# Attention and experts on one core: the output projection moved ahead of the first half's sums, and a late part of the norm moved on VectorE

## The chip, the cores and the metric

One NeuronCore of a Trainium2 chip runs the whole program. The metric is device time in microseconds (us) for one execution, as a median over runs. The engines are TensorE (matrix products and transposes), VectorE, ScalarE, GpSimd and SyncE, each with a queue of its own that runs in order; they meet only at semaphores. In the profile they are PE (PEld is its weight load, which overlaps), DVE, ACT, POOL and SP.

## What is computed

The input is 32 sequences of 256 tokens by 128 features. Each token is normalised once (`xn`); the result is the input plus an attention block of `xn` plus a mixture of eight experts of `xn`. Cut to what matters here:

```python
def _L0_attn_ref(target, w_qkv, w_proj, b_proj, ln_gamma, ln_beta):
    qkv = target @ w_qkv                       # 16 heads of 8
    ...
    scores = jnp.einsum('bhqd,bhkd->bhqk', q, k) * (1.0 / np.sqrt(HD))
    scores = scores * causal - (1.0 - causal) * NEG
    attn = jax.nn.softmax(scores, axis=-1)
    out = jnp.einsum('bhqk,bhkd->bhqd', attn, v)
    proj = out.transpose(0, 2, 1, 3).reshape(b, t, d) @ w_proj + b_proj
    x = proj + resid
    mu = jnp.mean(x, axis=-1, keepdims=True)
    var = jnp.var(x, axis=-1, keepdims=True)
    return (x - mu) * jax.lax.rsqrt(var + EPS) * ln_gamma + ln_beta
...
x = x + _L0_attn_ref(xn, ...) + _L0_ffn_ref(xn, ...)
```

## The kernel before

The program has three parts: normalising and routing (to about 100 us of the span), the attention loop (to about 577 us), and the expert tiles with the final sum. The change lies in the attention loop.

The loop takes one sequence a step, and each sequence passes through five stages in five successive steps: PROJECT (q and k), MAXIMA (largest score of each row), SOFT (scores, exponentials, first half of the weighted sums), FINISH (second half, division, output projection, norm) and LAST (the norm's last part). So 36 steps, 0 to 35; a step works on up to five sequences. The first four and the last six are written out, the 26 between run as a loop of two steps a turn.

The order of the work in a step is one list written by hand, `USES`. Each entry is a use of a PSUM buffer (`maxA`, `maxB`, `misc`, `head`, `wide0`, `wide1`), a name, and the stage that it belongs to. Every engine walks the same list and does its share of each entry, so the list sets the order on all queues, and also the order in which the uses of one buffer follow each other. Before a use TensorE waits until the previous use of that buffer has been emptied by its reader.

The entries that the prediction speaks of:

- `m0` to `m11` are the maxima, alternating between `maxA` and `maxB`. TensorE makes masked scores (L1068, L1072), and VectorE reduces them (L873). All of them go into `shift`; `shift` as an entry is TensorE's transpose of it (L1119), which waits for `m10` and `m11` to be reduced. ScalarE copies it (`shift_T`, L626), and SyncE writes it by four DMAs into rows of `q_diag` (L435), which the next step's `s0` waits for.
- `s0` to `s5` are scores of 1024 columns (L1054, L1058) in `wide0` and `wide1`; ScalarE makes exponentials (L630) into `probs`, GpSimd masks them (L537). `s2` and `s5` are masked over 1024 columns, the others over 512.
- `o0` and `o1` (L1089) are the weighted sums of the first and the second half of the heads, in `head`; `o0` follows in the same step and needs the masks of s0 to s2, `o1` stands early in the next step and needs all six. ScalarE copies both (L662).
- `oT0`, `oT1`, `onT` are transposes; VectorE divides (L880, L882), ScalarE copies `onT` (`o_nT`, L626).
- `proj` is the output projection (L1134), in `head`. VectorE's `add_and_measure` reads it: L898 adds, L901 and L905 measure, L907 adds a constant to the variance. GpSimd then raises it to a power (L567).
- `last` on VectorE (two L913, two L920) applies the norm of the previous step's sequence. It hangs on no buffer; `LAST_AFTER` names the entry behind which it stands.
- `qk` (L1096) and `v` (L1103) are products in `misc`.

On GpSimd's queue a step also holds two sendings of a tile to the experts' slots (two small copies and two indirect DMAs, L528, each), and two additions behind `s0` (L546, L548). SyncE's queue takes, in this order, the second half of q and k for the maxima (`load_half`, L396, L397, awaited by `m6`), the store of the new q and k (L419), the first half of the next (awaited by `m0`), and the four DMAs of `shift_T`.

Of the kernel before, what the change touches and what calls it, by code (L numbers as in the profile page):

```python
# [17 lines left out]
def attention_and_moe(nc, x, w_qkv, w_proj, b_proj, gamma, beta, w_router, w1, b1, w2, b2, out):  # L18
# [23 lines left out]
    with ctx:  # L42
        def sb(name, shape, dt=F32):
            return ctx.enter_context(nc.sbuf_tensor(name, shape, dt))

        def sem(name):
# [42 lines left out]
        shift = sb("shift", [P, QT, J, G])  # L89
# [147 lines left out]
        PROJECT, MAXIMA, SOFT, FINISH, LAST = range(5)  # L237
# [7 lines left out]
            ("maxA", "m6", MAXIMA), ("maxB", "m7", MAXIMA), ("wide0", "s2", SOFT),  # L245
            ("misc", "oT1", FINISH), ("maxA", "m8", MAXIMA), ("maxB", "m9", MAXIMA),
            ("head", "onT", FINISH), ("wide1", "s3", SOFT), ("maxA", "m10", MAXIMA),
            ("wide0", "s4", SOFT), ("maxB", "m11", MAXIMA), ("head", "o0", SOFT),
            ("misc", "shift", MAXIMA), ("wide1", "s5", SOFT), ("head", "proj", FINISH),
        ]  # L250

        LAST_AFTER, COPY_AFTER, SUM_AFTER, SEND_AFTER = "shift", "m8", "s0", ("m0", "s2")

        SCORES = [(0, (0,)), (0, (1,)), (1, (0, 1)), (0, (2,)), (0, (3,)), (1, (2, 3))]

# [977 lines left out]
```

## Time and profile before

| | |
|---|---|
| median of 3 runs | 863.75 us (862.82 to 864.38) |
| the profiled execution, its own time | 863.08 us |
| its span, first to last instruction | 861.3 us |
| TensorE matmul busy | 702.8 us (82%) |
| VectorE busy | 667.5 us (78%) |
| ScalarE busy | 553.5 us (64%) |
| GpSimd busy | 551.5 us (64%) |
| mean granted TensorE clock | 0.938 (1.00 in the loop) |

The page's shares of busy time are means over three very different parts. For this change the stretch from about 133 to 517 us matters, where each step looks like the one before it. There the timeline of one step, read for each engine beside the others, shows who waits for whom. The starts in a timeline are recorded; the ends of matmuls are modelled, so two matmuls can overlap by some 0.16 us.

### The profile page before, as it was taken

The numbers are of one execution on the slowest core, as the hardware profiler recorded it, in microseconds if no ns is written. First come the engines' busy times: TensorE is split into PE (matmuls) and PEld (weight loads), VectorE is DVE, ScalarE is ACT, GpSimd is POOL, SyncE is SP. The second block draws the span as 40 slices with busy tenths as digits, with TensorE's granted clock in tenths as the row PEclk, the third lists the DMA queues.
The fourth block names the chain that finished last, engine by engine and source line by source line (L and its number), as shares of the span: only waits on it lengthen the run. The fifth ranks groups of instructions, "written<-read, shape, count | busy, mean of one in ns | idle before, by whom it ended". The sixth has DMA issues, their size and how long they took to land. (4 is left out here: it accounts for less than half of the span.)

```text
span 861.3 us, 26078 instructions
## 1 busy us (share of the span) xinstructions
PE 702.8 (82%) x7698; PEld 524.5 (61%) x7700; DVE 667.5 (78%) x1570; ACT 553.5 (64%) x1125; POOL 551.5 (64%) x724
## 2 busy tenths in 40 slices
PE   0554399999999999999999998738999999999900
PEld 0332256666666666666666665427888898888800
DVE  5858868888888888888898888665777777777645
ACT  0571066767676767676767666627989999999800
POOL 6410067777877878787878777743666776667710
PEclk9986799999999999999999999967999999999955
DMA  8913132323232232323232323221332333323189
GB/s 260 397 8 123 32 98 76 111 76 109 89 98 89 96 105 83 105 80 105 80 104 80 106 80 125 69 80 50 87 84 81 85 83 83 86 78 85 55 259 335
DMA packets 107092, 92.85 MB, mean 108 GB/s; under 512 B 16554, under 2 KB 89394, under 8 KB 107060
## 3 DMA queue, kind: packets, MB, share of 16 engines
q1 hardware_dynamic: 89300, 69.82, 26.1%
q0 software_dynamic: 8704, 17.97, 6.5%
q10 hardware_dynamic: 9056, 4.66, 1.9%
q8 instruction: 17, 0.28, 0.1%
q14 instruction: 15, 0.12, 0.0%
HBM read 43.63 MB, written 48.51 MB: 107 GB/s over the span
## 5 line engine op out<-in xcount | busy, mean ns | idle before, releaser
L578 POOL DMA_INDIRECT parts_dram<-o_T,dest x144 | 161.0, 1118 | 84.1 <-issue 48.7
L630 ACT ACTIVATE probs<-wide 128x1024 f32<-128x1024 f32 x192 | 188.9, 1018 | 32.8 <-PE wide L1058 16.1
L528 POOL DMA_INDIRECT x_slots<-send,send_i x128 | 128.2, 1001 | 71.7 <-POOL send_i L523 40.9
L537 POOL TENSOR_SCALAR_AFFINE_SELECT probs<-probs 128x512 f32<-128x512 f32 (+1 forms) x192 | 146.4, 787 | 26.3 <-ACT probs L630 25.7
L873 DVE TENSOR_REDUCE shift<-bank_maxA 128x2 f32<-128x512 f32 (+1 forms) x192 | 131.9, 687 | 11.4 <-PE bank_maxA L1072 7.8
L873 DVE TENSOR_REDUCE shift<-bank_maxB 128x2 f32<-128x512 f32 (+1 forms) x192 | 131.4, 685 | 4.9 <-PE bank_maxB L1072 0.8
L687 ACT ACTIVATE probs<-wide,b_all 128x256 f32<-128x256 f32 x288 | 121.5, 478 | 15.7 <-PE wide L1202 9.2
L1089 PE MATMUL bank_head<-probs,v_aug 128*32 128x256 f32 (+1 forms) x2048 | 98.1, 333 | 23.0 <-POOL probs L537 23.0
L1202 PE MATMUL wide<-lgT,xnT_all 128*128 128x256 f16 x864 | 109.3, 277 | 3.0 <-DVE lgT L973 3.0
L960 DVE TENSOR_TENSOR probs<-probs 128x512 f16<-128x512 f32 x144 | 99.7, 692 | 4.9 <-ACT probs L693 1.1
L1068 PE MATMUL bank_maxA<-k_cat,q_diag 128*128 128x128 f16 (+1 forms) x512 | 75.8, 251 | 28.5 <-DVE shift L873 17.9
L1089 PEld LDWEIGHTS bank_head<-probs,v_aug 128*32 128x32 f32 x2048 | 59.0, 110 | 63.9 <-POOL probs L537 22.1
L1202 PEld LDWEIGHTS wide<-lgT,xnT_all 128*128 x864 | 78.9, 99 | 15.5 <-issue 4.1
L662 ACT ACTIVATE o_T<-bank_head 128x512 f32<-128x512 f32 x64 | 38.2, 597 | 67.3 <-PE bank_head L1089 67.3
L1054 PE MATMUL wide<-q_diag,k_cat 128*128 128x512 f16 x256 | 77.4, 386 | 0.0
L1068 PE MATMUL bank_maxB<-k_cat,q_diag 128*128 128x256 f16 (+1 forms) x512 | 75.4, 250 | 0.5 <-DVE shift L873 0.2
L1068 PEld LDWEIGHTS bank_maxA<-k_cat,q_diag 128*128 128x128 f16 x512 | 38.6, 99 | 51.1 <-DVE shift L873 27.0
L1068 PEld LDWEIGHTS bank_maxB<-k_cat,q_diag 128*128 128x128 f16 x512 | 42.4, 99 | 31.3 <-DVE shift L873 11.8
L1072 PE MATMUL bank_maxA<-mask,ident 128*128 128x256 f16 (+1 forms) x192 | 60.2, 314 | 0.0
L1072 PE MATMUL bank_maxB<-mask,ident 128*128 128x256 f16 (+1 forms) x192 | 60.1, 313 | 0.0
L1193 PE MATMUL bank_maxB<-xnT_all,probs 128*128 x864 | 55.1, 219 | 0.3 <-DVE probs L960 0.3
L1193 PE MATMUL bank_head<-xnT_all,probs 128*128 x864 | 55.1, 219 | 0.0
(172 smaller groups left out, 1313.8 us busy)
## 6 DMA issues: line engine op xcount, KB each, us to landing
qk_rows<-split SPq DMA_DIRECT2D x32, 512.0 KB, 3.2
x_slots<-fill SPq DMA_DIRECT2D x16, 585.0 KB, 9.0
fill<-x_slots SPq DMA_DIRECT2D x72, 130.0 KB
q_diag<-qk_rows SPq DMA_DIRECT2D x256, 32.0 KB
k_cat<-qk_rows SPq DMA_DIRECT2D x64, 128.0 KB
xn_all<-parts_dram SPq DMA_DIRECT2D x8, 1024.0 KB, 11.8
out<-x_all ACTq DMA_DIRECT2D x8, 512.0 KB, 9.6
parts_dram<-o_T,dest POOLq DMA_INDIRECT x144
```

Of the source, the lines that this page charges most:

```text
L528: pool.indirect_dma_start(out=x_slots, out_offset=bass.IndirectOffsetOnAxis(ap=send_i[:, u, c:c + 1], axis=0), in_=send[:, u, c, :], in_of ...
L537: pool.affine_select(out=part, in_=part, compare_op=ALU.is_ge, fill=0.0, base=0, pattern=[[0, n], [1, P]], channel_multiplier=-1).then_inc ...
L578: pool.indirect_dma_start(out=parts_dram, out_offset=bass.IndirectOffsetOnAxis(ap=dest[:, of, t:t + 1].bitcast(U32), axis=0), in_=y[:, of ...
L630: act.activation(probs[:, u, :], ps[:, :], ACT.Exp, scale=SCALE).then_inc(empty, 1)
L687: act.activation(hT[:, par, c, :], wide[par][:, S * c:S * (c + 1)], ACT.Gelu, bias=b1_all[:, bass.ds(e, 1), c:c + 1].rearrange("p a b -> p ...
L873: V.tensor_reduce(dst, ps[:, :].rearrange("p (j k) -> p j k", j=nh), axis=AX.X, op=ALU.max, negate=True).then_inc(empty, 1)
L960: V.tensor_tensor(hT_parts[:, par, 1, cs, :], hT[:, par, cs, :], hT_parts[:, par, 0, cs, :], ALU.subtract).then_inc(h_parts_ready, 1)
L1068: M(ps[:, keys * n_:keys * (n_ + 1)], q_diag[:, 1 - par, g, j, P * qt:P * (qt + 1)], k_cat[:, 1 - par, g, 0:keys], start=(n_ == 0), stop=F ...
L1072: M(dst, ident16[:, :], mask16[:, :].rearrange("p (o k) -> p o k", o=1).to_broadcast([P, nh, P]), start=False, stop=True, skip_group_check ...
L1089: last = M(dst, v_aug[:, of, kt, J * g + j, :], p_, start=(kt == 0), stop=(kt == 1), skip_group_check=True)
L1193: last = M(results[:, D * t:D * (t + 1)], hT_parts[:, par, hp, c, P * t:P * (t + 1)], w2_parts[:, wp_, bass.ds(e_2, 1), c, :].rearrange("p ...
L1202: last = M(wide[par][:, S * c:S * (c + 1)], w1_parts[:, wp_, bass.ds(e_1, 1), P * c:P * (c + 1)].rearrange("p a d -> p (a d)"), xgT[:, par ...
```

## The change

Two edits of the list, and nothing else. `proj` moves from the end of the step to the place behind `s4`, ahead of `m11`; `s5` moves ahead of `o0`; so the end of a step is s4, proj, m11, s5, o0, shift, where it was s4, m11, o0, shift, s5, proj. `LAST_AFTER` goes from `shift` to `m3`, so that VectorE runs `last` between the reductions of m3 and m4.

```diff
             ("head", "onT", FINISH), ("wide1", "s3", SOFT), ("maxA", "m10", MAXIMA),
-            ("wide0", "s4", SOFT), ("maxB", "m11", MAXIMA), ("head", "o0", SOFT),
-            ("misc", "shift", MAXIMA), ("wide1", "s5", SOFT), ("head", "proj", FINISH),
+            ("wide0", "s4", SOFT), ("head", "proj", FINISH), ("maxB", "m11", MAXIMA),
+            ("wide1", "s5", SOFT), ("head", "o0", SOFT), ("misc", "shift", MAXIMA),
         ]
 
-        LAST_AFTER, COPY_AFTER, SUM_AFTER, SEND_AFTER = "shift", "m8", "s0", ("m0", "s2")
+        LAST_AFTER, COPY_AFTER, SUM_AFTER, SEND_AFTER = "m3", "m8", "s0", ("m0", "s2")
```

The order of the uses of `head` changes with it: o1, onT, proj, o0 and no longer o1, onT, o0, proj. So o0 now waits for VectorE to read the projection (L898), and the projection no longer waits for o0's copy. On ScalarE the exponential of s5 stands ahead of the copies of o0 and shift_T.

## Rows read from the trace of the kernel before

**Rows 1.** Waits of 200 to 500 us: who waited for whom; total, times, longest.

```profile
DVE x L898 <- PE bank_head L1134: 26.0, 22, 1.2
...
PE bank_head L1089 <- POOL probs L537: 9.6, 21, 0.5
```

**Rows 2.** Timeline of TensorE, one step: start, us, engine, operation, idle before and releaser.

```profile
303.56 1.51 PE L1089 MATMUL bank_head<-probs,v_aug 128*32 128x256 f32 x32 [0.29 <-POOL probs L537]
...
306.63 0.59 PE L1054 MATMUL wide<-q_diag,k_cat 128*128 128x512 f16 x2
...
308.69 0.38 PE L1068 MATMUL bank_maxB<-k_cat,q_diag 128*128 128x256 f16 x2
...
312.67 1.51 PE L1089 MATMUL bank_head<-probs,v_aug 128*32 128x256 f32 x32
314.10 0.39 PE L1119 MATMUL bank_misc<-ident,shift 128*16 128x128 f32 x2
314.33 0.59 PE L1058 MATMUL wide<-q_diag,k_cat 128*128 128x512 f16 x2
314.89 0.71 PE L1134 MATMUL bank_head<-wp,o_nT 128*128 128x128 f32 x4
315.44 0.39 PE L1068 MATMUL bank_maxA<-k_cat,q_diag 128*128 128x128 f16 x4
...
317.70 1.51 PE L1089 MATMUL bank_head<-probs,v_aug 128*32 128x256 f32 x32 [0.47 <-POOL probs L537]
```

**Rows 3.** Timeline of GpSimd, the same step.

```profile
308.42 0.64 POOL L537 TENSOR_SCALAR_AFFINE_SELECT probs<-probs 128x512 f32<-128x512 f32 x1 [0.67 <-ACT probs L630]
...
310.39 1.67 POOL L537 TENSOR_SCALAR_AFFINE_SELECT probs<-probs 128x512 f32<-128x512 f32 x2
...
314.41 0.97 POOL L528 DMA_INDIRECT x_slots<-send,send_i  x1 [0.31 <-issue]
315.39 2.26 POOL L537 TENSOR_SCALAR_AFFINE_SELECT probs<-probs 128x512 f32<-128x512 f32 x3
```

**Rows 4.** Timeline of GpSimd, the first and the last L567 of 27 (26 steps).

```profile
133.60 0.72 POOL L567 TENSOR_TENSOR rstd<-mv,half 128x2 f32<-128x2 f32 x1
...
501.99 0.72 POOL L567 TENSOR_TENSOR rstd<-mv,half 128x2 f32<-128x2 f32 x1
```

**Rows 5.** Timeline of ScalarE, the exponential of s2 in that step.

```profile
309.65 1.03 ACT L630 ACTIVATE probs<-wide 128x1024 f32<-128x1024 f32 x1 [0.46 <-PE wide L1058]
```

**Rows 6.** Timeline of VectorE, that step: maxima m2 and m3, last, add_and_measure, next m0.

```profile
305.54 0.69 DVE L873 TENSOR_REDUCE shift<-bank_maxA 128x2 f32<-128x512 f32 x1
306.15 0.68 DVE L873 TENSOR_REDUCE shift<-bank_maxB 128x4 f32<-128x512 f32 x1
...
313.38 0.61 DVE L913 SCALAR_TENSOR_TENSOR y<-x,mv,gamma_bc 128x128 f32<-128x128 f32 x2
313.90 0.61 DVE L920 SCALAR_TENSOR_TENSOR x_all<-y,rstd,x_all 128x128 f32 x2
315.73 0.42 DVE L898 TENSOR_TENSOR x<-bank_head,xpb 128x256 f32<-128x256 f32 x1 [1.21 <-PE bank_head L1134]
...
317.06 0.63 DVE L907 TENSOR_SCALAR mv<-mv 128x2 f32<-128x2 f32 x1
317.60 0.68 DVE L873 TENSOR_REDUCE shift<-bank_maxA 128x4 f32<-128x512 f32 x1
```

**Rows 7.** Timeline of VectorE, L907 of the last sequence, with GpSimd idle.

```profile
574.35 0.17 DVE L907 TENSOR_SCALAR mv<-mv 128x2 f32<-128x2 f32 x1
```

**Rows 8.** Timeline of SyncE's queue, that step: issues of shift_T and of k_cat.

```profile
315.16 2.44 SPq L435 DMA_DIRECT2D q_diag<-shift_T  x4
...
319.55 0.43 SPq L397 DMA_DIRECT2D k_cat<-qk_rows  x1
```

**Rows 9.** Timelines of VectorE and GpSimd in the expert part.

```profile
701.09 0.43 DVE L958 CAST probs<-probs 128x512 f16<-128x512 f32 x1
...
700.59 1.29 POOL L578 DMA_INDIRECT parts_dram<-o_T,dest  x1 [0.30 <-issue]
```

## The prediction, made before the result was known

> **What bounds the kernel now.** I first asked which engine the attention loop waits for. The waits of the stretch 200 to 500 us show one wait of TensorE with a price that comes back each step: o1 (the second half's sums, L1089) waits for GpSimd's masks (L537), 21 times, 9.6 us [rows 1]. Two other waits lie where this change works: VectorE's first operation of the norm (L898) waits 1.2 us a step for the output projection [rows 1], and the projection itself, on TensorE, waits for o0's copy: s5 starts 0.23 us behind the shifts and needs 0.43 to issue, so TensorE is free at 314.76 and issues the projection at 314.89 [rows 2]. VectorE's wait costs nothing unless something waits for VectorE next.
>
> Next I closed the loop with the timelines of one step. On TensorE o1 starts at 303.56, s0 at 306.63 and the next o1 at 317.70: 14.14 us [rows 2]. GpSimd masks s0 from 308.42, then makes the two sums, masks s1 and s2 from 310.39, sends a tile (last descriptor job at 314.41, 0.97 us), and masks s3, s4, s5 from 315.39 to 317.65 without a gap; o1 starts 0.05 us later [rows 2, 3]. So the step's length is a closed chain: 3.07 us on TensorE from o1 to s0, then 1.79 us through the exponential to the mask of s0 (308.42 - 306.63), then 9.23 us of GpSimd's queue (317.65 - 308.42), then 0.05: 14.14. Neither the projection, nor the shifts, nor VectorE's norm is a member. Over the loop, GpSimd's power operation L567 (one a step) runs from 133.60 to 501.99 in 26 steps, 14.17 each [rows 4].
>
> What lies close behind the chain: the mask of s2 runs behind that of s1. The pair starts at 310.39 and ends at 312.06. A short mask takes 0.64 us alone (s0's), and 0.61 where the next overlaps its end; so s2's, the longer one, starts at 311.00. Its exponential ends at 310.68 (309.65 + 1.03) [rows 3, 5], and GpSimd starts a mask 0.1 to 0.2 us after such an end. So s2 has some 0.2 us of slack, no more. ScalarE was idle 0.46 us before that exponential, waiting for TensorE's s2 [rows 5]: s2 has no slack ahead of it.
>
> **The change, part by part.** It adds no instruction and no DMA; it reorders three engines.
>
> *VectorE's last part behind m3.* It is two operations L913 and two L920: they start at 313.38 and 313.90, 0.60 us for each pair, so 1.19 us with the usual overlap of 0.08 us [rows 6]. Before, they lie wholly in the wait of 1.2 us for the projection [rows 1]: they cost nothing. After, they stand between the maxima m3 and m4, where VectorE is busy: m2 starts at 305.54, m3 at 306.15, 0.61 us apart [rows 6], and m2 can't start earlier, because TensorE issues it behind o1, which GpSimd holds. So m4's reduction starts at 306.76 + 1.19 = 307.95 and m5's at 308.55, ending 309.24. TensorE's m7 uses the buffer that m5's reduction frees, so it starts at 309.30 and not at 308.69 [rows 2]: 0.61 us late. s2 follows m7 on TensorE, so its exponential starts at 309.65 + 0.61 = 310.26 and ends at 311.29. The mask of s2 starts 0.13 us later at 311.42, not at 311.00: +0.42 us. From there to o1 GpSimd's queue has no gap of its own that would absorb it (copies, two descriptor jobs, three masks). So **+0.42 us a step**, with ends of 0.3 and 0.6 for the slack that I took.
>
> *Projection ahead of m11, s5 and o0.* It needs o_nT's copy, which ScalarE makes before s3's exponential. With VectorE 1.1 us behind, TensorE reaches onT, s3 and s4 some 0.68 us later; s4 has issued at 312.92 and not at 312.24 (0.43 ahead of o0's start [rows 2], m11 between), and then it is the projection's turn. The copy, 0.68 us late too, ends at 312.31, in time. So its wait goes: 0.13 us of real idle time on TensorE, worth nothing, since TensorE waits longer at o1. In exchange VectorE's add_and_measure now stands ahead of m11's reduction. From the projection's issue to L898 it takes 0.84 us (314.89 to 315.73) [rows 2, 6], so L898 starts at 313.76 and ends 0.42 later; from L898 to the next reduction there are 1.87 us (to 317.60) [rows 6]. But 0.47 of these 1.87 are a collision: L907 (128 by 2 numbers) takes 0.63 us when it meets the masks and 0.17 where GpSimd is idle [rows 6, 7]. After, it comes at 315.09, inside a descriptor job, so I take 0.17: m11's reduction runs from 315.17 to 315.86.
>
> Next, the shifts wait for m11's reduction. o0 gets its buffer when L898 ends (314.18) and issues for 1.43 us (312.67 to 314.10) [rows 2], to 315.68; TensorE starts the shifts at 315.92, a new wait of 0.24 us. Queued behind them are m0, m1, qk and o1. The shifts take 0.23 us; m0 to qk take 1.79 us to qk's modelled end (317.70 less the wait of 0.47, less 315.44) [rows 2], and 0.16 less to the point where the next matmul could issue. So o1 is possible at 317.78 to 317.94, and some 0.2 later at the loop's jump, every second step. Against the start at 303.56 that is 14.2 to 14.6, while GpSimd gives 14.14 + 0.42 = 14.56. VectorE's new chain is just hidden. If L907 costs the full 0.63 us, it is 14.7 to 15.0 and binds.
>
> *The shifts, SyncE's queue.* The copy shift_T now follows the shifts at about 316.43. SyncE's four loads take 2.44 us from 316.86, and load_half for the second half follows: its last issue (k_cat) ends 4.82 us after the queue's start (319.55 + 0.43 - 315.16) [rows 8], at 321.68. m6 comes 0.43 us ahead of m7, that is 4.70 us after o1 [rows 2]: before, at 322.40, 2.4 us behind that issue, without a wait; after, 5.13 behind an o1 at 318.12, at 323.25, only 1.6 us behind it. No row shows when these loads land, so the bounds are nothing and 0.8 us less the 0.18 that m6 could be late before m7 notices. I take nothing, and keep the other end for the range.
>
> *s5 earlier.* s5's exponential now runs before o0's copy. It comes some 0.6 us earlier after o1 and buys nothing: the three masks already follow the descriptor job back to back [rows 3].
>
> *Collision of VectorE and GpSimd, weighed against a rule.* The row shows that VectorE isn't held by a descriptor job: a cast of 0.43 us at 701.09 lies inside one that took 1.29 us [rows 9], and keeps its time. So L907's 0.17 stands and the job may become 0.1 us longer. The Trainium skill, SBUF — State Buffer, section "Who interferes with whom", says that VectorE in a two-port mode and GpSimd exclude each other, and that the one that issues second blocks fully. By that rule, with the job as first owner, L907 would be held to the job's end and perhaps to the end of the masks; the cast shows otherwise, but no run here shows L907 itself in that place.
>
> **The sum.** The steps with the last part and all maxima are 4 to 31; in step 32 m6 waits for a DMA anyway, so of the 28 chains I count 27. 27 x 0.42 = 11.3 us. The profiled execution took 863.08 us (span 861.3), which becomes 874.4. The median of the runs is 863.75, 0.67 above it: 875.1.
>
> **The rivals.**
> - *VectorE's chain or SyncE's loads bind* (m11's reduction is ready late, TensorE stands at the shifts or m6 at its load). Speaks for it: covers of 0.1 to 0.3 us. Against: L907's 0.17. Price: 14.80 on average, +0.65 x 27 = 17.5: 881.
> - *VectorE is caught behind GpSimd.* L907 starts 0.7 us before the masks of s3 to s5, the last part ends 0.47 us before the mask of s0. If L907 starts behind the first mask, it is held to the last one's end, as it is now (317.06 in masks that end at 317.65) [rows 3, 6]; m11, the shifts, m0, m1, qk and o1 follow from there, some +2.8 us a step: about 940. It decides from 0.7 us of further delay.
> - *No change.* The mask of s2 has the slack that I deny it (0.6 us and not 0.2), and everything else stays hidden: 864.
> - *Faster.* The stall at o1 ends by s5's exponential, not by GpSimd's queue; then s5's earlier place takes 0.3 to 0.46 us a step away: 854. It decides if the masks had gaps before s5; the rows show a block of 2.26 us without one [rows 3].
> - *The change doesn't do what it says*: were VectorE's last part not delayed by m3 but run in a gap, only the no-change case would remain. The reductions m2 and m3 follow each other without one [rows 6], so the delay is there in any case.
>
> **How the numbers follow.** Forecast 0.62, own range 870 to 879 (0.3 to 0.6 a step). VectorE or SyncE binding 0.16. Caught behind GpSimd 0.06. No change 0.07. Faster 0.09. About 0.2% (1.7 us) is what a measurement of this kernel can tell from no change. The range of 868 to 884 takes in the first two cases (0.78) and the near edge of the others. Slower 0.84, within 0.07, faster 0.09.
>
> **What would show it.** In the profile after: steps of 14.5 to 14.6 us by L567; GpSimd's masks of s3 to s5 still in one block and o1 still behind them; L913 between the second and third reduction after o1; s2's exponential about 0.6 us later after o1 and GpSimd idle before the mask of s2; L907 at 0.17 us; TensorE waiting at the shifts for VectorE by 0.2 to 0.3 us. Wrong would be: L907 still at 0.6 us, m6 waiting for k_cat, or a step of 14.15 us with s2's mask back to back behind s1's.

## The result, and the profile after

| | before | after |
|---|---|---|
| median | 864.12 us (862.82 to 868.13) | 887.5 us (885.67 to 888.57) |
| ratio after to before | | 1.0259 (95% interval 1.024 to 1.0277) |
| the profiled execution, its span | 861.3 us | 885.1 us |
| mean granted TensorE clock | 0.938 (1.00 in the loop) | 0.938 (1.00 in the loop) |

The forecast was slower, 875.1 us. It is slower, and by twice as much: +23.4 and not +11.3 us, above the range of 868 to 884.

**Where the time went.** GpSimd's power operation, once a step, in the kernel after; start, length, operation:

```profile
133.73 0.72 POOL L567 TENSOR_TENSOR rstd<-mv,half 128x2 f32<-128x2 f32 x1
...
524.13 0.72 POOL L567 TENSOR_TENSOR rstd<-mv,half 128x2 f32<-128x2 f32 x1
```

(524.13 - 133.73) / 26 = 15.02 us a step, against 14.17 [rows 4]: +0.85 x 26 = 22.0 of the 23.8 us by which the span grew. The rest lies outside these 26 steps, nearly all of it behind them. The engines do no more than before: in this stretch TensorE is busy 356.7 us (356.4 before), GpSimd 290.5 (290.8), and VectorE even less, 305.9 and not 320.6. The 22 us are waits.

Waits of the kernel after, 200 to 500 us: who waited for whom; total, times, longest:

```profile
PE bank_maxA L1068 <- DMA k_cat<-qk_rows: 17.3, 20, 1.2
PE bank_head L1089 <- POOL probs L537: 3.5, 10, 0.3
```

The first line is new. TensorE's m6 waits in each step, 0.87 us on average, until the second half of q and k has landed. The wait that carried the prediction's chain, o1 for GpSimd's masks, is down from 9.6 us in 21 steps [rows 1] to 3.5 in 10. The page's chain that ended last names the same place:

```profile
PE 52%; SPq 14%; DMA 14%; DVE 8%; issue 7%; ACT 3%; DVEq 1%; ACTq 0%; POOLq 0%; POOL 0%
```

GpSimd has no share in it; SyncE's queue and the transfers have 28%, of which 3 are a load of the last part (`xn_all`) and not of the loop. The parts of that chain, from the timelines of TensorE and of SyncE after:

```profile
311.94 0.38 PE L1119 MATMUL bank_misc<-ident,shift 128*16 128x128 f32 x2
...
314.34 1.51 PE L1089 MATMUL bank_head<-probs,v_aug 128*32 128x256 f32 x32
...
320.33 0.39 PE L1068 MATMUL bank_maxA<-k_cat,q_diag 128*128 128x128 f16 x4 [1.14 <-DMA k_cat<-qk_rows]
...
327.22 0.38 PE L1119 MATMUL bank_misc<-ident,shift 128*16 128x128 f32 x2
```

```profile
312.80 2.43 SPq L435 DMA_DIRECT2D q_diag<-shift_T  x4
315.80 1.72 SPq L396 DMA_DIRECT2D q_diag<-qk_rows  x4
317.56 0.44 SPq L397 DMA_DIRECT2D k_cat<-qk_rows  x1
...
328.08 2.44 SPq L435 DMA_DIRECT2D q_diag<-shift_T  x4
```

From the shifts to SyncE's first issue 0.86 us (312.80 - 311.94), from there to the end of k_cat's issue 5.20 (318.00), to m6 2.33, from m6 to the next shifts 6.89: 15.28 us. That is the whole step; the chain is closed. In every second step SyncE goes from the shift loads to the q loads in 2.62 us instead of 3.00 (its loop holds two steps, and the jump lies there). Over the 26 steps those with the jump take 14.91 to 15.40 us, 15.16 on average, and the others 14.66 to 15.27, 14.90 on average.

What the prediction named as signs, in VectorE's and then GpSimd's timeline after:

```profile
316.93 0.68 DVE L873 TENSOR_REDUCE shift<-bank_maxB 128x4 f32<-128x512 f32 x1
317.52 0.60 DVE L913 SCALAR_TENSOR_TENSOR y<-x,mv,gamma_bc 128x128 f32<-128x128 f32 x2
318.05 0.61 DVE L920 SCALAR_TENSOR_TENSOR x_all<-y,rstd,x_all 128x128 f32 x2
318.57 0.68 DVE L873 TENSOR_REDUCE shift<-bank_maxA 128x2 f32<-128x512 f32 x1
...
326.34 0.18 DVE L907 TENSOR_SCALAR mv<-mv 128x2 f32<-128x2 f32 x1
```

```profile
322.89 1.09 POOL L537 TENSOR_SCALAR_AFFINE_SELECT probs<-probs 128x1024 f32<-128x1024 f32 x1 [1.10 <-ACT probs L630]
...
326.32 0.97 POOL L528 DMA_INDIRECT x_slots<-send,send_i  x1 [0.30 <-issue]
327.31 2.26 POOL L537 TENSOR_SCALAR_AFFINE_SELECT probs<-probs 128x512 f32<-128x512 f32 x3
```

`last` stands between two reductions, L907 takes 0.18 us, the three masks are one block as in [rows 3]. But GpSimd is idle 1.10 us before the mask of s2, and not some 0.4: s2 follows m6 on TensorE, and m6 is late by more than `last` makes it.

**When m6 starts sets the step.** This table is read from TensorE's and SyncE's timelines, one step a row: the start of m6 less that of o1; m6 less the end of k_cat's issue; the next o1 less m6; the sum of the first and third, which is the step from one o1 to the next.

| kernel, step | m6 after o1 | m6 after issue | next o1 after m6 | step |
|---|---|---|---|---|
| before, with the jump | 4.70 | 2.10 | 9.44 | 14.14 |
| before, without | 4.70 | 2.42 | 9.49 | 14.19 |
| after, with the jump | 5.99 | 2.33 | 9.29 | 15.28 |
| after, without | 5.61 | 2.33 | 9.29 | 14.90 |

Before, m6 waits for nothing and GpSimd's slack of some 0.2 us before the mask of s2 is part of the 9.44. After, the slack is used up: whatever m6 is late, the step is longer by that. The shortest of the four, before's 2.10 us from issue to m6, is the one that the prediction did not look at:

```profile
305.73 0.43 SPq L397 DMA_DIRECT2D k_cat<-qk_rows  x1
```

```profile
308.26 0.39 PE L1068 MATMUL bank_maxA<-k_cat,q_diag 128*128 128x128 f16 x4
```

These are rows of the kernel before, 308.26 - 306.16 = 2.10; the step of [rows 8] is the other one, with 2.42.

**When the load lands.** The views give no landing for a load that nobody waits for. But the trace holds the updates of the semaphore that m6 waits for (all but 1 to 2% of them), and the last one behind an issue of k_cat tells when it landed. Over the 26 steps this is 1.63 to 1.93 us after the issue's end in the kernel before, 1.78 on average, and 1.83 to 2.58 in the kernel after, 2.13 on average; there m6 starts 0.12 us behind it. So before, in the steps with the jump, m6 came only 0.04 to 0.2 us later than the load allowed. And after, the same load takes 0.35 us longer: some 0.35 of the 0.85 us a step are, by this estimate, the load's own longer time, and the rest is its later issue.

One landing of before can be read from the timelines of TensorE and SyncE as well. In step 32, with two loads of weights ahead in SyncE's queue, m6 does wait for it, 3.22 us behind the issue's end (539.75 - 536.53):

```profile
539.75 0.40 PE L1068 MATMUL bank_maxA<-k_cat,q_diag 128*128 128x128 f16 x4 [1.75 <-DMA k_cat<-qk_rows]
```

```profile
536.09 0.44 SPq L397 DMA_DIRECT2D k_cat<-qk_rows  x1
```

### The profile page after: what moved, and what is told of

It is laid out like the page before. It is cut to its first block, busy times and chain, and to the rows that moved or that the text cites. A ratio compares the mean times of both kernels' runs of the same rounds, so it can differ in the third digit from the quotient of the medians.

```text
span 885.1 us, 26117 instructions
## 1 busy us (share of the span) xinstructions
PE 704.0 (80%) x7698; PEld 524.6 (59%) x7700; DVE 651.2 (74%) x1570; ACT 556.5 (63%) x1125; POOL 550.3 (62%) x724
## 4 chain that ended last, share of the span: by engine, by line
PE 52%; SPq 14%; DMA 14%; DVE 8%; issue 7%; ACT 3%; DVEq 1%; ACTq 0%; POOLq 0%; POOL 0%
PE wide L1202 11%; DMA k_cat<-qk_rows 9%; SPq L435 8%; PE bank_head L1193 6%; SPq L396 5%; PE bank_maxB L1193 5%; PE bank_head L1089 5%; PE wide L1054 3%; PE wide L1058 3%; PE bank_maxA L1068 3%; DMA xn_all<-parts_dram 3%; PE bank_maxB L1068 3%; PE bank_misc L1111 2%; PE bank_maxA L1072 2%; PE bank_maxB L1072 2%
## 5 line engine op out<-in xcount | busy, mean ns | idle before, releaser
L1068 PEld LDWEIGHTS bank_maxA<-k_cat,q_diag 128*128 128x128 f16 x512 | 35.2, 99 | 89.4 <-DVE shift L873 49.9
```

The lines of the kernel that those rows point to most:

```text
L1068: M(ps[:, keys * n_:keys * (n_ + 1)], q_diag[:, 1 - par, g, j, P * qt:P * (qt + 1)], k_cat[:, 1 - par, g, 0:keys], start=(n_ == 0), stop=F ...
```

## The experiments

The theory, S or the loads theory in the expectations: the new order makes the shifts late against o1; SyncE's four shift loads and the five loads of the second half follow them in order, and m6 waits for the last. Its rivals: the late mask of s2 (the prediction's own term, by `last` behind m3) sets the step and m6 only waits in time that would be lost anyway; or s5, the projection or the sums alone do it. All ratios are to runs of the kernel before on the same chip.

### e1: the order alone

```diff
-        LAST_AFTER, COPY_AFTER, SUM_AFTER, SEND_AFTER = "m3", "m8", "s0", ("m0", "s2")
+        LAST_AFTER, COPY_AFTER, SUM_AFTER, SEND_AFTER = "m1", "m8", "s0", ("m0", "s2")
```

This is against the kernel after. `last` can't go back to its old place: with the projection ahead of it, add_and_measure would overwrite what it reads.

> The new order of proj, m11, s5, o0 and shift, but VectorE's last part behind m1, where VectorE waits for q and k anyway (it can't stay behind shift, since it must come ahead of the next projection's norm). Theory S (SyncE's queue): the step is the closed chain shift, shift_T, four issues, five issues of load_half, landing, m6, and back to shift; the last part is no member, so 15.0 to 15.1 us a step and 884 to 888 us, with m6 still waiting about 1 us for k_cat. Theory V (the last part between m3 and m4 delays the mask of s2 and GpSimd's queue): without it the step falls to 14.15 to 14.3 us and the time to 864 to 868.

Measured: 888.38 us, ratio 1.0279 (1.0254 to 1.0303), 15.01 us a step. The wait is there without `last` behind m3:

```profile
PE bank_maxA L1068 <- DMA k_cat<-qk_rows: 12.9, 20, 1.1
```

So the order costs as much without `last` behind m3, and that place adds nothing to it.

### e2: `last` behind m3 alone

```diff
-        LAST_AFTER, COPY_AFTER, SUM_AFTER, SEND_AFTER = "shift", "m8", "s0", ("m0", "s2")
+        LAST_AFTER, COPY_AFTER, SUM_AFTER, SEND_AFTER = "m3", "m8", "s0", ("m0", "s2")
```

> The old order, and only VectorE's last part moved behind m3. The prediction's own term says +0.42 us a step through s2's mask and GpSimd's queue: 14.56 us a step, 875 us. Theory S has nothing against that here, since shift keeps its place ahead of s5 and proj: its chain would be 14.4 us. Rival: the last part is hidden and the step stays at 14.15 us, 864.

Measured: 876.78 us, 1.0153 (1.013 to 1.0176), 14.64 us a step. GpSimd's timeline shows the prediction's term, a gap before the mask of s2 where there was none:

```profile
302.00 0.63 POOL L537 TENSOR_SCALAR_AFFINE_SELECT probs<-probs 128x512 f32<-128x512 f32 x1
302.96 1.09 POOL L537 TENSOR_SCALAR_AFFINE_SELECT probs<-probs 128x1024 f32<-128x1024 f32 x1 [0.33 <-ACT probs L630]
```

Steps without a wait for the load take 14.52 to 14.57 us (some +0.36); in ten of the 26, though, nearly all of them with the jump, m6 waits 0.3 to 1.1 us for k_cat and the step takes 14.6 to 15.4. The loads join in here already, with the old order.

### e3: the kernel after, the second half's loads ahead of the shift loads

```diff
-                if has(s, MAXIMA):
-
-                    b = s - MAXIMA
-                    if has(s - 1, SOFT):
-                        name, before = use(s - 1, "s5")
-                        sp.wait_ge(filled[name], before + 1)
-                    sp.wait_ge(rows_stored, b * 16 + 16)
-                    sp.nop(nofuse=True)
-                    load_half(b, 1 - par, 1)
...
                     load_half(s, par, 0)
+                    if has(s, SOFT):
+                        name, before = use(s, "s5")
+                        sp.wait_ge(filled[name], before + 1)
+                    sp.nop(nofuse=True)
+                    load_half(s, par, 1)
```

> The changed kernel, with SyncE's loads for the second half (load_half, awaited by m6) issued ahead of the four DMAs of shift_T and not behind them, at the same step's s5. Theory S: m6 no longer waits, and what is left is the prediction's chain through GpSimd: 14.56 us a step, 874 to 877 us. If VectorE's chain (proj, norm, m11, shift) is what holds the step, it stays at 881 to 888.

Measured: 871.17 us, 1.0076 (1.0055 to 1.0097), 14.50 us a step, some 3 us below what was expected. SyncE issues k_cat ahead of the shift loads (line numbers behind the edit are lower by 4):

```profile
305.31 1.73 SPq L396 DMA_DIRECT2D q_diag<-qk_rows  x4
307.08 0.43 SPq L397 DMA_DIRECT2D k_cat<-qk_rows  x1
307.68 2.44 SPq L431 DMA_DIRECT2D q_diag<-shift_T  x4
```

m6 starts 6.6 us after the issue, and not 2.3, and never waits for it. Of the 23.4 us, 16.3 (887.5 - 871.2) are gone by moving SyncE's issues alone. What stays, 0.33 us a step, is `last`'s term, and its mark is the one of e2, GpSimd idle before the mask of s2:

```profile
302.35 1.09 POOL L533 TENSOR_SCALAR_AFFINE_SELECT probs<-probs 128x1024 f32<-128x1024 f32 x1 [0.31 <-ACT probs L626]
```

### e4: e1 and e3 together

Edit: `LAST_AFTER` as in e1, SyncE's order as in e3.

> The new order with the last part behind m1, and SyncE's loads for the second half ahead of shift_T's DMAs. Theory S with the prediction's term: both prices are gone, 14.15 us a step, 862 to 866 us. If it stays above 870, a third cause is in the new order itself.

Measured: 868.39 us, 1.0055 (1.0033 to 1.0076), 14.35 us a step; above the 862 to 866 us that were expected. m6 comes 4.9 us after o1, 0.2 late, with no wait for the load. The new place of `last` isn't free: there it waits 0.4 us a step for GpSimd's power operation, which the reductions behind it share:

```profile
DVE x_all L916 <- POOL rstd L563: 8.6, 21, 0.5
```

### e5 and e9: one more issue, k_cat's load in two halves

In the kernel before (e5) and the kernel after (e9):

```diff
-                sp.dma_start(k_cat[:, par, gs, :], kr[:, gs, :]).then_inc(half_loaded[h], 16)
+                for g in ((gs,) if h == 0 else (slice(2, 3), slice(3, 4))):
+                    sp.dma_start(k_cat[:, par, g, :], kr[:, g, :]).then_inc(half_loaded[h], 16)
```

> The kernel before, with k_cat's load for the second half in two DMAs of half the size: one issue (0.43 us) more on SyncE's queue ahead of m6, nothing else. Theory S: the kernel before already stands at the edge of SyncE's chain (14.0 to 14.15 of its 14.17 us), so nearly all of it shows: 14.45 to 14.55 us a step, 871 to 875 us. Rival, the prediction's reading that the loads have 0.5 us or more of room: 864.

> The changed kernel with the same edit as the run with one more issue on the kernel before: k_cat's load for the second half in two DMAs, 0.43 us more of issuing ahead of m6. There the loop grew by 0.03 us a step. Theory S: here SyncE's chain binds, so the edit shows, 0.2 to 0.45 us a step (the halves may land sooner): 893 to 900 us. If TensorE, VectorE or GpSimd bind in the changed kernel, it stays within 886 to 890.

Measured: e5 867.38 us, 1.0041 (1.0023 to 1.0059); e9 892.92 us, 1.0329 (1.0306 to 1.0351), but only 15.07 us a step, 0.05 over the kernel after. Both lie between the ranges of the theory and of its rival. The dose was not what it was meant to be. The issue is 0.47 us longer (0.90 to 0.95 us instead of 0.43), but the last half of k_cat is smaller and lands sooner: in e9, whose m6 always waits, m6 starts 1.57 to 2.18 us after the issue (2.50 in the first of the 26 steps), 1.82 on average, against 1.95 to 2.70 and 2.25 on average in the kernel after. So e9 tells little, and e5 doesn't tell how near the edge the kernel before stands. e11 and e12 were made for that.

### e6: s5 ahead of o0, alone

```diff
-            ("wide0", "s4", SOFT), ("maxB", "m11", MAXIMA), ("head", "o0", SOFT),
-            ("misc", "shift", MAXIMA), ("wide1", "s5", SOFT), ("head", "proj", FINISH),
+            ("wide0", "s4", SOFT), ("maxB", "m11", MAXIMA), ("wide1", "s5", SOFT),
+            ("head", "o0", SOFT), ("misc", "shift", MAXIMA), ("head", "proj", FINISH),
```

> The kernel before, with s5 alone moved ahead of o0: the shifts come 0.43 us later on TensorE, projection and VectorE's last part stay. Theory S: SyncE's chain grows by 0.43 us less what slack there is: 14.45 to 14.6 us a step, 871 to 877 us, m6 waiting for k_cat. Rival: the price of the changed order is in the projection and VectorE's norm ahead of m11; then this stays at 864.

Measured: 873.66 us, 1.0133 (1.0086 to 1.018), 14.57 us a step. The number fits, the mechanism does not: m6 waits for k_cat in only three of the 26 steps, 1.2 and 1.0 us in the first two and then 0.2 us once. The projection waits for o0's copy in each step, as s5 no longer stands between the two:

```profile
PE bank_head L1134 <- ACT o_T L662: 8.5, 21, 0.4
```

In the kernel before this wait was 0.13 us behind s5's 0.43 [rows 2]. With it o1 no longer waits for GpSimd: from 200 to 500 us the list of waits has no such row.

### e7: GpSimd's two additions earlier

```diff
-        LAST_AFTER, COPY_AFTER, SUM_AFTER, SEND_AFTER = "shift", "m8", "s0", ("m0", "s2")
+        LAST_AFTER, COPY_AFTER, SUM_AFTER, SEND_AFTER = "shift", "m8", "m0", ("m0", "s2")
```

> The kernel before, with GpSimd's two additions ahead of the mask of s0, where it waits 0.67 us for the exponential, and not behind it. If GpSimd's chain through o1 alone holds the kernel before, the step falls by the 0.2 us of slack that s2's mask has: 13.95 us, 857 to 859 us. If SyncE's chain stands at 14.1, it falls by 0.1 at most: 861 to 864 us.

Measured: 864.08 us, 0.9996 (0.998 to 1.0013), 14.13 us a step. It takes the additions out of the queue between the masks and shows what lies behind GpSimd's chain. Steps alternate: 13.98 us, with m6 4.70 us after o1, and 14.24 to 14.59 us in the steps with the jump. In six of these m6 starts 4.88 to 5.20 us after o1, as soon as k_cat has landed. In the other six it starts at 4.82: there m4 is already late (2.86 us behind its o1 at 194.35, against 2.73 at 208.47), because VectorE's reduction of m2, which frees its buffer, ends only at 194.30; the load had landed less than 0.1 us before it was needed. From m6 to the next o1 these steps also take 9.38 to 9.43 us, and the others 9.28; where that 0.1 us comes from was not traced. So when o1 comes 0.2 us sooner, the gain is given back in the next o1. SyncE's loads, and VectorE's reduction of m2 beside them, stood directly behind GpSimd's chain in the kernel before.

### e8: s5 ahead of o0, loads as in e3, additions as in e7

> As the run with early additions, with s5 ahead of o0 and SyncE's loads for the second half ahead of shift_T's DMAs, so that SyncE's chain is out of the way. Theory S and the prediction's chain through GpSimd together: 13.9 to 14.0 us a step, 856 to 860 us. If the longer wait of the projection for o0's copy (0.4 us more, as s5 no longer fills it) reaches o1, 862 to 868.

Measured: 871.2 us, 1.0093 (1.0069 to 1.0117), 14.45 us a step, above both ranges. The load is out of the way (m6 6.9 to 7.3 us after its issue) and the step is that of e6, with the same wait of the projection, 8.4 us in 21 steps. So e6's loss stays when the loads are out of the way.

### e10: the projection behind s4, the rest in the old order

Against the kernel after, with `LAST_AFTER` as in e1:

```diff
-            ("wide1", "s5", SOFT), ("head", "o0", SOFT), ("misc", "shift", MAXIMA),
+            ("head", "o0", SOFT), ("misc", "shift", MAXIMA), ("wide1", "s5", SOFT),
```

> The new place of the projection alone: behind s4, with m11, o0, shift and s5 behind it in the old order, and VectorE's last part behind m1. Theory S: the shifts still stand behind VectorE's norm (m11's reduction is the last of it), so they start as late as in the changed kernel, SyncE's chain is as long, and m6 waits for k_cat: 883 to 889 us. Rival: it is s5 ahead of the shifts that makes SyncE late, and without it SyncE has 0.43 us back: 872 to 878.

Measured: 889.11 us, 1.0279 (1.0262 to 1.0297), steps of 14.92 and 15.03 us. Again the number fits and the mechanism doesn't. m6 does not wait for k_cat; o1 waits 0.70 us in each step, for GpSimd, and GpSimd for ScalarE's s5. From the timelines of TensorE, ScalarE and GpSimd:

```profile
308.85 1.51 PE L1089 MATMUL bank_head<-probs,v_aug 128*32 128x256 f32 x32 [0.35 <-DVE x L898]
```

```profile
310.91 0.36 ACT L626 ACTIVATE shift_T<-bank_misc 16x256 f16<-16x256 f32 x1
311.33 1.02 ACT L630 ACTIVATE probs<-wide 128x1024 f32<-128x1024 f32 x1
```

```profile
312.49 1.09 POOL L537 TENSOR_SCALAR_AFFINE_SELECT probs<-probs 128x1024 f32<-128x1024 f32 x1 [0.56 <-ACT probs L630]
```

o0 waits for VectorE to read the projection out of their common buffer; o0 and the shifts hold s5 back, and its mask ends the step. So a projection ahead of o0 makes o0 and the shifts late in both orders that were tried; s5 ahead of them, as in the kernel after, saves GpSimd's chain and leaves SyncE's.

### e11 and e12: one more issue, k_cat's load whole

In the kernel after (e11) and the kernel before (e12), the first of the four q loads of the second half is split:

```diff
-                    sp.dma_start(q_diag[rows, par, gs, j, :], qr[j, :, gs, :]).then_inc(half_loaded[h], 16)
+                    for g in ((slice(2, 3), slice(3, 4)) if (h, j) == (1, 0) else (gs,)):
+                        sp.dma_start(q_diag[rows, par, g, j, :], qr[j, :, g, :]).then_inc(half_loaded[h], 16)
```

> The kernel after with one more descriptor issue ahead of the load of k_cat for the second half: the first of its q loads is made as two DMAs of one group each, so that the load of k_cat itself keeps its size. Loads theory (the after's step is a closed chain of the shifts, SyncE's issues, the landing of k_cat and m6): k_cat is issued 0.43 us later in each of 26 steps, so the step is 15.35 to 15.45 us against the after's 15.02, and the time 896 to 899 us. GpSimd theory (the after's step is set by the later mask of s2, and the wait of m6 merely takes up time that would be waited elsewhere): a step within 0.1 us of the after's, 885 to 891 us.

> The same edit in the kernel before. Loads theory with no slack left before: m6 begins to wait, +0.2 to +0.3 us a step, 869 to 872 us. Loads theory with 0.4 us or more of slack, or GpSimd's queue alone: within 2 us of the kernel before, and m6 waits 0.1 us or less a step.

Measured: e11 897.21 us, 1.0363 (1.033 to 1.0396), and (535.31 - 135.51) / 26 = 15.38 us a step, +0.36 for 0.47 to 0.51 us of issue. The difference is the landing: m6 starts 2.14 us after k_cat's issue on average, and 2.25 in the kernel after. The rival's 885 to 891 is excluded. Waits and SyncE's timeline of e11:

```profile
PE bank_maxA L1069 <- DMA k_cat<-qk_rows: 24.1, 20, 2.3
```

```profile
322.21 2.23 SPq L397 DMA_DIRECT2D q_diag<-qk_rows  x5
```

e12: 871.04 us, 1.0069 (1.0044 to 1.0094), 14.36 us a step, +0.19. The kernel before has no 0.4 us to spare at this load. Rows of TensorE and GpSimd in e12:

```profile
306.66 1.51 PE L1090 MATMUL bank_head<-probs,v_aug 128*32 128x256 f32 x32 [0.46 <-POOL probs L538]
...
311.69 0.40 PE L1069 MATMUL bank_maxA<-k_cat,q_diag 128*128 128x128 f16 x4 [0.17 <-DMA k_cat<-qk_rows]
```

```profile
313.48 1.86 POOL L538 TENSOR_SCALAR_AFFINE_SELECT probs<-probs 128x512 f32<-128x512 f32 x2
...
317.68 1.06 POOL L529 DMA_INDIRECT x_slots<-send,send_i  x1 [0.30 <-issue]
```

m6 starts 5.03 us after o1 and not 4.70; the masks of s1 and s2 take 1.86 us together and not 1.67 [rows 3]: of 0.33 us, 0.14 vanish in the slack and 0.19 reach GpSimd's queue, at the end of which o1 stands. This step is 0.27 us longer than its like in the kernel before; the other 0.09 is the descriptor job, 1.06 us and not 0.97 [rows 3]. o1 still waits for GpSimd, 0.46 us. A list of waits alone would have put the loss down to GpSimd.

### The law of m6 over the runs

| kernel, step | m6 after o1 | step | difference |
|---|---|---|---|
| e9 | 5.43 | 14.72 | 9.29 |
| e1 | 5.48 | 14.77 | 9.29 |
| e2 | 6.10 | 15.39 | 9.29 |
| e11 | 7.16 | 16.45 | 9.29 |

These are single steps of four kernels in which m6 waits for k_cat, and the difference is that of the kernel after: from m6 to the next o1 it takes the same 9.29 us, whether `last` is behind m3 or not. In e7 and e12, where `last` is behind the shifts, it is 9.38 to 9.39 in the steps with the jump when m6 waits.

## Why the prediction was right in sign and wrong in size

- **The chain now** (o1, s0, its mask, GpSimd's queue): right as far as it went. It was taken for the only near bound besides the mask of s2. e7 and e12 show a third as near: the load of k_cat, in every second step; e7 shows VectorE's reduction of m2 beside it. A detail of the reading: `last` does not lie in VectorE's wait of 1.2 us but ahead of it (it ends at 314.51, L898 starts at 315.73 [rows 6]); that it cost nothing stays true.
- **`last` behind m3, +0.42 us a step**: right. It showed some +0.36 in the steps of e2 without a wait for the load, and +0.33 in e3. (That e2's 876.78 us comes near the forecast of 875.1 is luck in part: ten of its steps wait for the load, which the forecast has at nothing.) The slack of 0.2 us before the mask of s2 was 0.14 to 0.2. In the kernel after this term is hidden: m6 is late by more than `last` makes it, and e1, without it, takes as long. The two delays don't add; the longer one counts. So the sign came out right by a term that does not set the step of the kernel after.
- **Projection ahead of m11 and o0**: L907's 0.17 us came out (0.18), no mask held VectorE, and the shifts start 1.65 us behind o0 (327.22 - 325.57) instead of 1.43 [rows 2], a wait of 0.22 where 0.24 was expected. The 14.2 to 14.6 us for VectorE's chain are not contradicted: e4, with the loads away, makes 14.35.
- **SyncE's queue: this is the step that failed.** "the bounds are nothing and 0.8 us less the 0.18 that m6 could be late before m7 notices. I take nothing." The wait that was put at nothing cost 0.52 us a step: 15.02 us against the 14.50 of e3, where the loads are out of the way and `last`'s 0.33 is what stays; together the 0.85. The working itself allowed for this: m6 starts 5.73 us after o1 on average, 5.02 in e3, so it is 0.71 late, and the slack takes 0.19; the upper end was 0.8 less 0.18. Three things were wrong. The first is the choice between the ends: m6 was to start 1.6 us behind the issue, and no step of the stretch that the prediction reads showed it less than 2.06 us behind; nothing spoke for this end. The landings in the trace of before, 1.63 to 1.93 us, already make it a wait. And not every row was silent: in step 32, which the prediction sets aside, m6 does wait, 3.22 us behind the end of its load's issue, as shown above. The second is the range. "keep the other end for the range" was not done: 0.42 + 0.62 = 1.04 us a step, times 27, is 28 us, so that end is 892 us, and the range stops at 884. The third is the step that was read. SyncE's 4.82 us from the queue's start to k_cat's end are those of [rows 8]; with the loop's jump it is 5.20, in every second step. There before's m6 stood 2.10 us behind its issue, not 2.4, and after, at the prediction's own times, it would stand only 1.2 behind it.
- **Closing the loop.** The prediction followed SyncE from the shifts to m6 of one step and measured against o1. But m6's lateness moves s3, s4, the projection and so the next shifts. In the kernel after this loop closes at 8.39 + 6.89 us. Before, the shifts came 5.84 us after m6 (314.10 - 308.26, [rows 2]); the new order puts 1.05 us more in between, the projection and s5 ahead of the shifts and the wait for the projection's buffer. That the load lands 0.35 us later than before could be read from no row of before; it, too, lengthens this loop.
- **s5 earlier buys nothing**: holds for what it gives, as the masks stay one block. It was not seen that it costs: e6 alone is 1.3% slower.
- **The rivals.** "VectorE's chain or SyncE's loads bind" was the one that happened, by its second half, at 0.85 us a step and not at the 0.65 that it was priced at: 881 against 887.5. Neither a block of VectorE behind GpSimd nor a gain from s5 showed.
- **The rule on shared ports.** That VectorE isn't held inside a descriptor job came out: L907 at 326.34 starts 0.02 us behind the job that runs from 326.32 to 327.29 and took 0.18 us, and so in all 25 steps between 145 and 507 us (0.175 to 0.183). The Trainium skill, SBUF — State Buffer, section "Who interferes with whom", says that of VectorE in a two-port mode and GpSimd the one that issues second blocks fully. This trace does not agree for L907 beside this job, if L907 runs in such a mode, which no run here shows.

No version tried beats the kernel before. With SyncE's loads moved out of the way the new order comes to 868.4 us (e4), and GpSimd's chain, which it doesn't shorten, leaves nothing below.

What stays open: the landing of k_cat varies. Where m6 waits for it, m6 starts from 1.8 us after the issue in e12 to 2.7 in e2 and in the kernel after, with single steps at 3.2 (e2) and 3.0 (e11); why it lands later in the new order, and what it meets there, was not tried. Nor was it settled why e9's median is 5.4 us above that of the kernel after, with only 1.3 us of it in the loop of the execution that was profiled.

## What to carry to other kernels

When a queue that works in order (here SyncE's DMAs) starts later, ask for each transfer behind it how long ahead of its use it was issued, over all steps of an unrolled loop and not in one; a transfer that nobody waits for has no landing time in the views, and its shortest margin without a wait is what the timelines give (here the semaphore's updates in the trace gave the landing itself). A shorter margin than any that was seen should be costed as a wait, up to the full shortfall, and that end belongs in the range. Then close the loop through that queue as well, and take the longest loop, not the sum of the delays.

## What was not expected of the hardware

- The strided load of 128 KB (k_cat) was used 1.95 to 2.70 us after its issue ended (2.25 on average) in the kernel after, which waits for it; with two loads of 64 KB instead (e9) it was 1.57 to 2.18 (1.82 on average, one step 2.50), which gave back most of the 0.47 us that the additional issue took.
- The same L907, 128 by 2 numbers, took 0.63 us at the end of masks [rows 6] and 0.18 beside a descriptor job. Over the loop VectorE is busy 14.7 us less in the slower kernel. A lower busy time said nothing of the kernel's time.
- SyncE's loop jump costs 0.38 us (3.00 - 2.62 from the shift loads to the q loads), in every second step. In the kernel after the steps with it are 0.26 us longer than the others (15.16 and 14.90 on average).
